# The spread of the reciprocals moved forward in each unit of a masked attention kernel, and the mean's row to unit 4

## What was changed

The spread of unit n-1 moves ahead of the products in `beside`, except in units 1, 2 and 3. VectorE's copy of it moves from the end of the unit to a place ahead of the casts, the low halves and the second group of convolution steps; the first group of convolution steps now comes before the low half of the attended rows. All four chunks of the mean are put through Wo in unit 3 (two in unit 3 and two in unit 4 before), and the mean's row is made in unit 4 in another bank (unit 5 before). The lists that divide the convolution steps stay as they are.

```diff
-FIRST_COLUMN = 160
+FIRST_COLUMN, MEAN_AT, OPENING_UNITS = 160, 3, (1, 2, 3)
...
-                  5: [(("MB",), (X_PAIR + 1,))],
+                  4: [(("MB",), (N_BANK,))],
...
                 row += [(("S", k), scores_in(k)) for k in joint_scores(n)[1:]]
+            if n and n not in OPENING_UNITS:
+                row += [(("R", n - 1), (O_BANK,))]
             row += beside.get(n, [])
-            if n:
+            if n in OPENING_UNITS:
                 row += [(("R", n - 1), (O_BANK,))]
...
         if n in ADD_AT:
             add_attended(ADD_AT.index(n))
+        conv_to(CONV_BY[n][0])
+        if n and n not in OPENING_UNITS:
+            copy_spread(n - 1)
         for j, at in ATTENDED_AT.items():
             if n == at + 1:
                 low_of_attended(j)
-        conv_to(CONV_BY[n][0])
         for key in order.units[n]:
             work(key)
         if n > 1:
             low_of_context(n - 2)
         if n == 1:
             choose(nc, dve, m, len(GROUPS) - 1)
-        if n in (3, 4):
-            mean_through_wo((2 * n - 6, 2 * n - 5))
+        if n == MEAN_AT:
+            mean_through_wo(range(DC))
...
         invert(n)
-        if n:
+        if n in OPENING_UNITS:
             copy_spread(n - 1)
```

## The program it belongs to

```python
q = x.transpose(0, 2, 1) @ Wq.T                      # x: 8 x 512 x 1024, eight heads of 64
scores = scale * einsum('bhqd,bhkd->bhqk', qh, qh)   # queries, keys and values are all q
logits = (scores * cmask + (1 - cmask) * NEG) * rmask
ctx = einsum('bhqk,bhkd->bhqd', softmax(logits), qh)
x = x + transpose(ctx.reshape(B, T, D) @ Wo.T)
x = x + causal_conv(x, cond)                         # 8 taps, depthwise
```

## Where the time went without the edit

| | |
|---|---|
| median of three runs | 174.96 us |
| profiled execution, its own time | 175.11 us |
| its span, core 0, the slowest | 173.4 us |
| spans of the eight cores | 167.8 to 173.4 us |
| TensorE matmuls busy | 144.7 us (83%) |
| VectorE busy | 99.0 us (57%) |
| ScalarE busy | 93.0 us (54%) |
| GpSimd busy | 42.1 us (24%) |
| granted TensorE clock, mean of core 0 | 0.906 |
| chain that ended last | PE 63%, DVE 16%, ACT 9%, issue 4% |

### Profiler output for the unedited kernel

One profiled execution on the slowest core, in us unless ns is written; L12 is line 12 of the kernel. 1 busy time (PEld: TensorE's weight loads), 2 busy tenths in 40 slices (PEclk: granted clock), 3 DMA queues, 4 the chain that ended last, 5 costly groups with the idle time before them and its releaser, 6 DMA issues.

```text
span 173.4 us, 3292 instructions; the slowest of 8 cores (167.8 to 173.4 us)
## 1 busy us (share of the span) xinstructions
PE 144.7 (83%) x1214; PEld 110.5 (64%) x1214; DVE 99.0 (57%) x287; ACT 93.0 (54%) x228; POOL 42.1 (24%) x47
## 2 busy tenths in 40 slices
PE   0984979989997946899979999999999999679630
PEld 0442969969656725767757787777777787456520
DVE  6976234373231776207796877886765553668540
ACT  3063217978208554368794857798779552311110
POOL 6270000000000782084222022213124704001020
PEclk9996599999999995579999999999999999955895
DMA  2864499700000330000000000000000413000101
GB/s 11 237 151 152 140 224 347 262 4 2 0 0 4 97 87 4 0 0 0 4 2 0 0 4 0 4 0 0 8 0 0 183 62 121 2 4 0 60 11 66
DMA packets 3575, 9.76 MB, mean 56 GB/s; under 512 B 480, under 2 KB 480, under 8 KB 3552
## 3 DMA queue, kind: packets, MB, share of 16 engines
q1 hardware_dynamic: 2272, 5.25, 10.6%
q0 software_dynamic: 1280, 4.23, 8.0%
HBM read 7.38 MB, written 2.10 MB: 55 GB/s over the span
## 4 chain that ended last, share of the span: by engine, by line
PE 63%; DVE 16%; ACT 9%; issue 4%; DMA 3%; POOL 2%; POOLq 0%; DVEq 0%
PE bank L1313 14%; PE pair L1194 10%; PE bank L1326 9%; PE pair L1255 7%; DVE weights_then_rows L1681 4%; PE bank L1345 4%; ACT prob_short L1442 4%; PE bank L1218 3%; PE pair L1218 3%; DMA xg<-x_rows,token_at 3%; PE bank L1288 3%; PE bank L1355 2%; DVE choice L298 2%; DVE wo_by_row L1616 1%; PE pair L1250 1%
## 5 line engine op out<-in xcount | busy, mean ns | idle before, releaser
L1442 ACT ACTIVATE prob_short<-pair,neg_max_short 128x576 f32<-128x576 f32 x36 | 26.5, 736 | 29.4 <-DVE neg_max_short L1625 29.3
L1625 DVE CUSTOM_DVE_ANT_0 pair<-pair,mask_row_short 128x576 f32<-128x576 f32 x36 | 26.7, 779 | 15.8 <-PE pair L1255 12.1
L1194 PE MATMUL pair<-ident,prob_short 128*128 128x128 f32 (+1 forms) x180 | 28.3, 291 | 0.0
L1681 DVE SCALAR_TENSOR_TENSOR weights_then_rows<-xg,weights_then_rows 128x512 f32<-128x512 f32 (+1 forms) x35 | 23.2, 674 | 0.5
L1194 PEld LDWEIGHTS pair<-ident,prob_short 128*128 128x128 f32 (+1 forms) x180 | 19.4, 141 | 5.9 <-issue 5.8
L1313 PE MATMUL bank<-turned_short,v_short 128*64 128x128 f32 x256 | 18.4, 288 | 4.9 <-DVE spread_short L1634 4.9
L273 POOL DMA_INDIRECT xg<-x_rows,token_at x8 | 7.9, 989 | 48.8 <-DVE token_at L306 47.2
L1313 PEld LDWEIGHTS bank<-turned_short,v_short 128*64 128x64 f32 x256 | 14.4, 142 | 7.9 <-DVE spread_short L1634 6.1
L1255 PE MATMUL pair<-q_parts_short 64*128 64x288 f32 x192 | 17.0, 308 | 1.1 <-DVE q_parts_short L1600 1.1
L1451 ACT ACTIVATE turned_short<-pair 128x512 f32<-128x512 f32 x32 | 17.2, 589 | 0.6 <-PE pair L1194 0.6
L1794 POOL TENSOR_TENSOR weights_then_rows<-weights_then_rows,x_by_channel 128x512 f32<-128x512 f32 x7 | 9.0, 1279 | 29.2 <-ACT x_by_channel L1509 29.2
(11 more groups left out here) (138 smaller groups left out, 251.4 us busy)
## 6 DMA issues: line engine op xcount, KB each, us to landing
x_by_channel<-x SPq DMA_DIRECT2D x2, 1024.0 KB, 9.9
weights_then_rows<-wqT SPq DMA_DIRECT2D x1, 1024.0 KB, 7.4
weights_then_rows<-woT SPq DMA_DIRECT2D x1, 1024.0 KB, 14.5
wo_by_row<-wo SPq DMA_DIRECT2D x1, 1024.0 KB, 16.6
xg<-x_rows,token_at POOLq DMA_INDIRECT x8, 3.8
out<-weights_then_rows,token_at POOLq DMA_INDIRECT x8
mask<-maskT SPq DMA_DIRECT2D x1, 4.0 KB, 2.0
```

Of the source, the lines that this page charges most:

```text
L1194: return nc.tensor.matmul(out, rows, m.ident[:], start=True, stop=True, is_transpose=True)
L1442: nc.scalar.activation(r.prob[:, n % 2, hh, :].rearrange("p (a k) -> p a k", a=2), s[:, :, 0:HALF], ACT.Exp, bias=r.neg_max[:, n % 2, hh:h ...
L1625: nc.vector.tensor_tensor_reduce(s, s, r.mask_row[:].rearrange("p (a k) -> p a k", a=2), -SCALE, BIG, ALU.add, ALU.min, r.neg_max[:, n % 2 ...
L1681: ins = nc.vector.scalar_tensor_tensor(y, m.xg[:, j, tap:tap + cols], m.xg[:, j, PAD + D + tap:PAD + D + tap + 1], y, ALU.mult, ALU.add)
```

## Expected

TensorE was taken to bound the kernel, waiting mostly for VectorE's late copy of the spread. 1.9 + 2.5 + 2.2 + 1.1 - 1.0 = 6.7 us took 175.0 to 168.3, stated as 168.8 us for the slowest core, range 165.0 to 173.0.

## Measured

New time over old: 0.9589, so faster.

The changed kernel takes 167.81 us (median, 167.28 to 168.65) against 175.0 us for the kernel before (174.61 to 175.69, timed beside it). The ratio is 0.9589 with a 95% interval of 0.9539 to 0.9640, so it is faster by 4.1%. The forecast of 168.8 us, with a range of 165.0 to 173.0 us, holds.

A forecast was written before the change was run, and what follows sets the result against it.

The forecast's parts named there:

- the 1.9 us won of the 3.1 us wait: Unit 4: the copy at 66.15 us moves ahead of two casts and two mean steps; 1.9 of 3.1 us counted as won.
- the casts' 1.85 us: Unit 4: the two casts of 1.85 us stand ahead of the copy at 66.15 us, which now comes before them.
- the first slow stretch: Behind the 3.1 us wait: clock 0.53 for 10.2 us; full clock would save 4.4 us, counted at half, 2.2 us.
- The doubt about the clock: Start of unit 4: mean steps leave some 1.4 us of wait, where the clock may fall instead; each stretch counted at half.
- 2.5 us of waits: Later waits for the copy, 1.3 us before 92 us and another of 1.49 us, go nearly whole: 2.5 us won.
- 1.1 us of clock: Second slow stretch, behind the 1.49 us wait: clock 0.54 for 11.1 us; counted at half, 1.1 us won.
- 1.0 us of new waits: The spread waits anew for the normalisation ahead of it, since both use one bank: some 1 us lost.
- The 1.3 us wait before 92 us: A TensorE wait for the copy of the spread, expected to go nearly whole as part of the 2.5 us.
- The way to the other side: Fifteen units wait 0.3 us each for normalisation and the clock drops at unit 4 anyway: 177 us; chance of slower 0.05.

## Review

### Why the prediction was right, and which terms were off

The result, 167.81 us, lies 1.0 us under the forecast. The main cause is this: between units 3 and 6 TensorE waited 2.9 to 5.0 us on six of eight cores for VectorE's copy of the spread, because a low half, or a low half and two casts, in the queue ahead of that copy had been stretched beside GpSimd's work on Wo, and TensorE then ran at half clock (the two cores without that wait were the two shortest, 167.8 and 169.1 us). Two mean steps placed in unit 4 were what brought those VectorE steps beside GpSimd's. With the mean steps moved to unit 3 alone the kernel took 172.28 us against 175.47; with the mean's row moved to unit 4 as well, 170.97 us against 175.59. Placing the spread and its copy forward in the last four units gave the second share, 1.3 to 2.6 us: with that one thing undone the changed kernel took 170.37 us instead of 167.81, and 1.3 us of the difference stands in the stretch behind unit 16.

**What the forecast had right.** It said that VectorE's late copy of the spread was what TensorE waited for, that units without such a wait would gain nothing, and that part of the gain would be clock. The waits for the copy went from 7.6 to 0.2 us on the slowest cores, and units 6 to 16 changed by +0.2 us. The kernel before, with its 3.1 us wait filled by useless products, took 173.18 us against 175.59 (ratio 0.987, 0.982 to 0.993), and on the four cores where the filling covered the wait the clock stayed at 1.00 behind it, where the kernel before had 0.50 behind a wait of 3.1 us: there the idle stretch is what lowers it. The Trainium skill, "TensorE: Matmul & The Clock Gate", section "What's actually happening", says that the array runs at either 1.2 or 2.4 GHz depending on how busy it has been; by that rule, the trace agrees, with 0.50 and 1.00 in stretches that lie wholly in one state.

**Unit 4: right in size, by the wrong part.** The forecast put the 1.9 us won of the 3.1 us wait to the copy being placed ahead of the casts. The size came true: on core 0 the waits before the attended products of units 4 and 5 were 0.23 and 3.11 us and are 1.45 us and nothing, 1.9 us less. The runs show that the placement is not what brings it. With only the mean's part made, units 3 to 6 took 20.8 us as a mean of the cores, nearly as with everything (20.2); with only the spread's place changed they took 25.6 us against 25.4 before, since the wait moved to the next spread, 1.8 to 4.0 us: VectorE was as late with its maxima and its normalisation as before. The failed step is the reading of the casts' 1.85 us as a fixed cost of the queue. They take 0.47 us when GpSimd is not at work beside them, and moving the mean steps takes them out of its way. That the size came out right by another path is luck.

On core 0 of the kernel before the wait of 3.11 us adds up (an estimate from its rows): the low half took 0.84 us and the casts 1.38 us more than alone, 2.2 us, and the remaining 0.9 us is part of the two mean steps' own time of 1.2 us. That own time was not saved: in unit 3 the steps make the attended product of unit 4 wait 1.2 us more.

The kernel before shows it already, when GpSimd's rows are read next to VectorE's. Core 5 of the kernel before, where GpSimd's four steps form one block (start, length, work):

```profile
59.80 4.95 POOL L1773 TENSOR_TENSOR wo_lo<-weights_then_rows,wo_hi 128x512 fp32r<-128x512 f32 x4
...
60.63 4.27 DVE L1651 TENSOR_TENSOR ctx_lo_short<-context_short,ctx_hi_short 128x128 fp32r<-128x128 f32 x1 [0.89 <-ACT ctx_hi_short L1467]
...
66.95 0.48 PE L1313 MATMUL bank<-turned_short,v_short 128*64 128x128 f32 x2 [4.90 <-DVE spread_short L1634]
```

The subtraction with both inputs in SBUF starts at 60.63, takes 4.27 us and ends at 64.90, just after GpSimd's block (64.75). On core 0 GpSimd works from 60.39 and from 63.47, and there the subtraction (61.93, 1.13 us) ends at 63.06 after the first block, and the casts (64.19, 1.85 us) at 66.04 after the second (65.96). The mean step there, with one input in PSUM, keeps its 0.68 us through the start of the second block.

Core 1 of the same kernel, with the same two mean steps in unit 4, had no such wait:

```profile
61.92 0.29 DVE L1651 TENSOR_TENSOR ctx_lo_short<-context_short,ctx_hi_short 128x128 fp32r<-128x128 f32 x1 [0.38 <-ACT ctx_hi_short L1467]
...
63.34 0.47 DVE L1608 CAST last_queries_short<-q_parts_short 64x128 fp32r<-64x128 f32 x2
...
64.25 1.09 PE L1313 MATMUL bank<-turned_short,v_short 128*64 128x128 f32 x16
```

Its blocks lay at 59.55 to 62.04 and 63.81 to 66.32 us. On this core and on core 7 the clock had fallen earlier, so that the maxima of unit 4 came 8.55 us behind those of unit 3, and not 7.35; the low half then met only the end of the first block and the casts the gap. In the changed kernel those maxima come 8.6 us behind on every core, and the casts no longer have the mean steps ahead of them. So what decides is where VectorE's steps fall beside GpSimd's, and a shift of a microsecond changes it. The Trainium skill, "SBUF — State Buffer", section "Who interferes with whom", says that a VectorE instruction with two SBUF inputs contends with a GpSimd instruction that reads SBUF, and its section "SBUF: two separate sides" says that whichever starts first holds the shared ports "for the whole instruction" while the other is blocked. For the subtraction the trace agrees that one is blocked and not slowed, since it ended 0.16 us behind a block of 2.5 us whether it had begun 1.5 us (core 0) or 1.9 us (core 3) after the block's start; but the block lasted through up to four GpSimd instructions in a row, and not one. The casts, which read one tensor each, behaved alike by their rows. No run took GpSimd's work away alone, so that this is the cause is argued and not shown by a run of its own: it rests on the ends, which on all eight cores of the kernel before lie 0.08 to 0.17 us behind the end of a block wherever a step was stretched. Transfers did not stretch the casts: while the casts of core 0 ran, from 64.19 to 66.04 us, the DMA share was 0.00.

With only the casts moved to later units the kernel took 174.15 us (ratio 0.9927, 0.9854 to 1.0000): six cores had 1.1 us of wait or less and two had 4.4 and 4.5 us, by the subtraction. So the casts are part of it, and the slowest core is one on which the low half was caught instead.

**The clock: counted at half, worth more.** The forecast gave 2.2 us for the first slow stretch, counting it at half because the longer unit 3 might drop the clock elsewhere. Units 3 to 6 gave 6.1 us between the slowest cores, where wait and clock together had been set at 4.1. By an estimate from the rows, the slow stretch cost 4.4 us before (9.43 busy us at 0.53) and 1.5 us on core 3 after (units 4 to 5 took 6.83 us there, 5.33 on the cores at full clock), so the clock gave 2.9 us. With the 1.9 us of waits that is 4.8; a wait of the spread in unit 4 (0.74 us) and one of the mean's row for its bank (0.69 us), which the forecast did not count, went too. The doubt about the clock was just: three of eight cores in the profiled execution (2, 3 and 6) still fell to half clock, with 0.50 on core 3 from 57 to 62 us, and these are the three longest. The other five stayed at 1.00 with the same schedule. The reason was only in part the one given. The wait at the start of unit 4 was 1.45 us, as forecast at 1.4, and on core 6 the clock fell right behind it. On cores 2 and 3 it was at 0.50 before that wait, from 56 us on, behind a wait of 1.03 us for ScalarE in unit 3 that all eight cores had, and that stood in the kernel before as well. Why these two fell and the others held is open.

**Later waits and new waits: as forecast in kind, less in size.** Forecast were 2.5 us of waits and 1.1 us of clock won against 1.0 us of new waits, 2.6 us in all. Behind unit 6 the slowest cores measured -2.4 us in the tail, +0.7 in units 16 to 19 and +0.2 in units 6 to 16, 1.4 us won in all. Two waits of attended products for the copy, of 1.49 and 1.22 us, went from the joint units' end. Spreads of the joint units now wait 0.47, 0.63 and 0.80 us for the normalisation, of which the 0.63 us stood before; over the whole kernel such waits grew from 1.3 to 2.3 us, the 1.0 us that was forecast. Not forecast was a wait of 1.5 us for a low half in the tail, which core 0 of the kernel before did not have. The 1.3 us wait before 92 us gave 0.75 us (units 8 to 9 took 5.45 us, 6.21 before). It was lost again in units 6 to 7, 6.48 against 5.52 us, and not by the spread: with the spread alone moved they took 5.57, and with the mean's part alone 6.67. The mean's row, a unit earlier, lets GpSimd's additions start earlier, and these meet a low half (1.19 us) and the first two convolution steps (1.88 us, 0.88 before) in unit 6. So the first part gave 2.0 us more than forecast and the later parts 1.2 us less, and that the sum came within 1.0 us is partly luck.

**The way to the other side.** The forecast's case for a slower kernel assumed that each of fifteen units would wait 0.3 us for the normalisation. Such waits appeared, but only 0.4 us in all in two units before the joint ones and 1.9 us in three joint ones; elsewhere VectorE was through before the spread was due.

### What to carry to other kernels

When a VectorE row is several times longer than the same operation elsewhere, read GpSimd's rows of the same microseconds before you count it as work: its length is then a matter of place, and moving something else by a microsecond can remove it. Placing a copy earlier only helps if the engine that makes it is not itself late for the step behind; otherwise the wait moves to the next consumer. And price a wait of TensorE with the slow stretch behind it: here a wait of 3.1 us had 10.2 us at a clock of 0.53 behind it.

### What the runs showed of the hardware

- A VectorE subtraction of 128x128 with two SBUF inputs took 0.29 us alone and up to 4.40 us beside GpSimd (the latter with the wait filled), and ended within 0.2 us of GpSimd's block of four steps. Two casts of 64x128 took 0.47 us alone and 1.85 to 2.23 us beside it. VectorE steps that read one operand from PSUM (0.67 and 0.77 us) kept their length.
- The changed kernel, in one execution, held the clock at 1.00 on five cores and fell to 0.50 on three in units 3 and 4, with waits of TensorE that differ little: 1.45 us at the start of unit 4 on core 0, which held it, and on core 6, which did not; 1.03 us in unit 3 on cores 2 and 3, which fell behind it, and on all the others too.
- A kernel's slowest core can be another after a change: core 0 gained 11.0 us of span (173.4 to 162.4), the slowest only 7.9.
